# Latent attention in a decoder block: the order of the score maxima and of the units

**Trace summary.** How to read it: one execution, slowest core, us unless ns; L and a number is a source line. 1 busy time by engine, 2 the same in 40 slices (tenths; PEclk the granted TensorE clock), 3 DMA queues, 4 the chain that set the end, 5 groups by cost and what they waited for, 6 DMA issues and landing times.

```text
span 2885.2 us, 43672 instructions
## 1 busy us (share of the span) xinstructions
PE 2721.5 (94%) x16662; PEld 1706.4 (59%) x16663; DVE 1395.0 (48%) x3906; ACT 1089.0 (38%) x2028; POOL 299.1 (10%) x457
## 2 busy tenths in 40 slices
PE   7999999999999999999999999989999999987998
PEld 4565665446565665455556565455556565457997
DVE  3434465644434466644333457643443565643443
ACT  3444232543444232543443332534442423531221
POOL 1000010122000010122000010122000010123111
PEclk9999996989999996999999997999999996988999
DMA  3000000001000000001000000001000000032111
GB/s 96 12 12 1 15 1 1 2 13 41 12 12 0 15 1 1 2 13 41 11 12 1 15 1 1 1 13 46 12 6 1 15 1 1 2 127 90 53 54 38
DMA packets 32425, 57.09 MB, mean 20 GB/s; under 512 B 6980, under 2 KB 23442, under 8 KB 31858
## 3 DMA queue, kind: packets, MB, share of 16 engines
q1 hardware_dynamic: 27490, 41.56, 4.5%
q0 software_dynamic: 4752, 13.02, 1.2%
HBM read 40.24 MB, written 14.32 MB: 19 GB/s over the span
## 4 chain that ended last, share of the span: by engine, by line
PE 87%; DVE 4%; ACT 3%; issue 3%; POOL 2%; DMA 0%; SPq 0%; DVEq 0%; ACTq 0%; POOLq 0%
PE ps L942 9%; PE ps L1189 9%; PE ps L1157 8%; PE ps L914 8%; PE ps L887 8%; PE ps L1207 6%; PE ps L872 5%; PE ps L932 5%; PE ps L1278 4%; PE ps L1292 4%; PE ps L897 4%; PE ps L1034 3%; PE ps L1052 2%; PE ps L843 1%; PE ps L1063 1%
## 5 line engine op out<-in xcount | busy, mean ns | idle before, releaser
L1157 PE MATMUL ps<-arena 32*128 32x512 f32 (+3 forms) x1536 | 482.6, 646 | 13.6 <-DVE arena L1552 10.2
L780 ACT ACTIVATE arena<-ps 128x1024 f32<-128x1024 f32 (+1 forms) x320 | 300.2, 938 | 458.1 <-PE ps L1189 457.5
L1380 DVE TENSOR_REDUCE neg_max<-ps 128x1 f32<-128x128 f32 (+7 forms) x256 | 193.9, 758 | 567.4 <-PE ps L917 567.2
L1189 PE MATMUL ps<-arena 32*128 32x256 f32 (+1 forms) x2560 | 402.5, 426 | 0.0
L942 PE MATMUL ps<-arena 128*128 128x512 f32 (+3 forms) x768 | 319.9, 504 | 5.0 <-ACT arena L698 0.9
L1189 PEld LDWEIGHTS ps<-arena 32*128 32x128 f32 x2560 | 241.6, 206 | 137.2 <-issue 108.0
L698 ACT ACTIVATE arena<-ps 128x512 f32<-128x512 f32 (+3 forms) x384 | 188.0, 490 | 297.2 <-PE ps L932 295.1
L914 PE MATMUL ps<-arena 128*128 128x512 f32 (+3 forms) x768 | 290.7, 489 | 4.4 <-ACT arena L707 4.4
L1157 PEld LDWEIGHTS ps<-arena 32*128 32x128 f32 x1536 | 196.2, 219 | 75.3 <-DVE arena L1562 23.5
L887 PE MATMUL ps<-turned_t,arena 128*128 128x512 f32 x512 | 228.8, 600 | 1.1 <-ACT turned_t L669 1.1
L1547 DVE TENSOR_REDUCE arena<-ps 128x1 f32<-128x512 f32 x256 | 167.0, 686 | 127.6 <-PE ps L1157 127.3
(11 more groups left out here) (215 smaller groups left out, 3822.5 us busy)
## 6 DMA issues: line engine op xcount, KB each, us to landing
arena<-in_w_qkv SPq DMA_DIRECT2D x32, 384.0 KB, 3.0
arena<-in_w SPq DMA_DIRECT2D x2, 4096.0 KB, 16.9
xin<-in_x SPq DMA_DIRECT2D x5, 1024.0 KB, 5.6
xres_ids<-sorted_res SPq DMA_DIRECT2D x35, 129.0 KB, 2.2
xin<-sorted_rows SPq DMA_DIRECT2D x35, 128.0 KB, 2.0
w_out<-in_w_out SPq DMA_DIRECT2D x1, 1024.0 KB
out<-xin,out_row POOLq DMA_INDIRECT x35, 2.8
sorted_res<-xin SPq DMA_DIRECT2D x4, 129.0 KB, 2.5
```

Of the source, the lines that this page charges most:

```text
L780: nc.scalar.activation(mprobs_t[n % BUFS][:, 2 * pair:2 * pair + 2, 0:QUARTER + more], ps[:, bank:bank + 2, 0:QUARTER + more], ACT.Exp).th ...
L1157: nc.tensor.matmul(ps[:, MAX_BANK[m], 0:n], q_heads_t[rows_j, g, t * P:(t + 1) * P], k_heads_t[rows_j, g, c * BANK:c * BANK + n], start=Tr ...
L1189: last = nc.tensor.matmul(ps[:, 3 + j, kb * QUARTER:kb * QUARTER + n_q], k_heads_t[rows_j, g, keys_at:keys_at + P], q_heads_t[rows_j, g, ( ...
L1380: nc.vector.tensor_reduce(neg_max[:, par, t:t + 1], ps[:, buf:buf + 2, :].rearrange("p a n -> p (a n)")[:, 0:n], AX.X, ALU.max, negate=Tru ...
```

**Old kernel.**

| what | value |
|---|---|
| median of three runs | 2880.3 us |
| the profiled execution's own time | 2886.93 us |
| its span in the profile | 2885.2 us |
| TensorE busy, matmuls | 2721.5 us (94%) |
| VectorE busy | 1395.0 us (48%) |
| ScalarE busy | 1089.0 us (38%) |
| GpSimd busy | 299.1 us (10%) |
| mean granted TensorE clock | 0.943 |
| chain that ended last, TensorE's share | 87% |

**Reference program.**

```python
q = (x @ Wq.T).reshape(b, t, N_HEADS, HEAD_DIM).transpose(0, 2, 1, 3)
latent = layernorm(x @ Wdkv.T, ln_g, ln_b)
k = (latent @ Wuk.T).reshape(b, t, N_HEADS, HEAD_DIM).transpose(0, 2, 1, 3)
v = (latent @ Wuv.T).reshape(b, t, N_HEADS, HEAD_DIM).transpose(0, 2, 1, 3)
q = apply_rope(q)
k = apply_rope(k)
scores = jnp.einsum('bhqd,bhkd->bhqk', q, k) / np.sqrt(HEAD_DIM)
scores = jnp.where(causal, scores, -jnp.inf)
attn = jax.nn.softmax(scores, axis=-1)
out = jnp.einsum('bhqk,bhkd->bhqd', attn, v).transpose(0, 2, 1, 3).reshape(b, t, D_MODEL)
```

**Patch.** The units are walked in another order: first quarters 0 and 1 of all four groups, then quarters 2 and 3. 16 chunks run ahead of the first item, where it was 54. Two chunks go on running inside each half of an item; ahead of an item, further chunks are issued in fours until six chunks of the next unit have been issued. Counted through by the new plan, that is four ahead of items 1, 4, 7, 10, 15, 22 and 29, and eight ahead of item 12. Seven banks serve the first 12 slots, then three. The statistics and scales of the next sequence's rows are taken in two halves, behind units 9 and 10, where it was one piece at units 12 and 13.

```diff
--- before.py
+++ after.py
@@ -67,7 +67,7 @@
 BUFS = 4
 
 QUARTER = T // 4
-UNITS = [(g, q) for g in range(NG) for q in range(4)]
+UNITS = [(g, 2 * half + q) for half in range(2) for g in range(NG) for q in range(2)]
 FIRST_CHUNK = [0]
 FIRST_ITEM = [0]
 for _, q_ in UNITS:
@@ -76,8 +76,9 @@
 CHUNKS, ITEMS = FIRST_CHUNK[-1], FIRST_ITEM[-1]
 MAX_SLOTS = CHUNKS + len(UNITS)
 TURN_LEAD, TAKE_LEAD = 3, 4
-ALONE = FIRST_CHUNK[4]
-ISSUED = ALONE + 6
+WIDE = 12
+ISSUED = 16
+LEAD = 6
 
 
 def unit_of(firsts, n):
@@ -114,7 +115,7 @@
     taken |= {turn_count(u, TURN_LEAD): turn_count(u, TAKE_LEAD) + 1 for u in range(len(UNITS))}
     banks, needs, last = [], [], {}
     for m in range(MAX_SLOTS):
-        bank = m % 7 if m < ALONE else m % 3
+        bank = m % 7 if m < WIDE else m % 3
         banks.append(bank)
         needs.append(taken[last[bank]] if bank in last else None)
         last[bank] = m
@@ -123,12 +124,30 @@
 
 MAX_BANK, MAX_NEEDS = plan_banks()
 K_BANK = (0, 1, 6, 7)
-XP_AFTER = tuple(ALONE + 12 * t + 6 for t in range(NT))
+NEXT_STATS = (9, 10)
+XP_AFTER = tuple(60 + 12 * t for t in range(NT))
+
+
+def plan_chunks():
+
+    before, issued = [], ISSUED
+    for n in range(ITEMS):
+        ahead = n if n < FIRST_ITEM[-2] - 1 else FIRST_ITEM[-2]
+        wanted = min(FIRST_CHUNK[unit_of(FIRST_ITEM, ahead) + 1] + LEAD, CHUNKS)
+        while issued < wanted:
+            issued = min(issued + GROUP, CHUNKS)
+        before.append(issued)
+        issued = min(issued + GROUP, CHUNKS)
+    return before
+
+
+ISSUED_BEFORE = plan_chunks()
+LAST_TURN = FIRST_ITEM[-2] - 1
 
 
 def chunks_by(n, block):
 
-    return min(ISSUED + 2 * (2 * n + block + 1), CHUNKS)
+    return min(ISSUED_BEFORE[n] + 2 * (block + 1), CHUNKS)
 
 
 def item_of(n):
@@ -545,9 +564,9 @@
                 nc.gpsimd.tensor_tensor(out, x, y, op).then_inc(pool_step, 1)
                 pool.wait_ge(pool_step, step())
 
-            def self_scales(step, b, use):
-
-                for h in range(2):
+            def self_scales(step, b, use, halves=range(2)):
+
+                for h in halves:
                     var, u, v, s2 = part(mv[:, :, 1], h), part(tmp1, h), part(tmp2, h), part(scale2, h)
                     pool.wait_ge(stats_ready, norm_count(b, use, h))
                     combine(step, u, var, part(c_eps5, h), ALU.add)
@@ -610,9 +629,9 @@
                                             channel_multiplier=-1).then_inc(mdiag_done, 1)
 
                 for u in range(len(UNITS)):
-                    if u == 12:
-                        self_scales(step, b, NORM_NEXT)
                     keep_causal(u)
+                    if u in NEXT_STATS:
+                        self_scales(step, b, NORM_NEXT, [NEXT_STATS.index(u)])
 
 
                 for h in range(2):
@@ -1218,12 +1237,14 @@
                     turn_keys(use)
                 chunks(6, ISSUED)
                 pe.wait_ge(kt_taken, b * (2 * NG) + 2 * NG)
-                pe.wait_ge(ms_taken, b * MAX_SLOTS + chunk_count(ALONE - 1, TAKE_LEAD) + 1)
+                pe.wait_ge(ms_taken, b * MAX_SLOTS + WIDE)
                 issued = ISSUED
                 for n in range(ITEMS):
-                    if issued == CHUNKS and chunks_by(n - 2, 1) < CHUNKS:
-                        turn_max(len(UNITS) - 1)
+                    chunks(issued, ISSUED_BEFORE[n])
+                    issued = ISSUED_BEFORE[n]
                     for pair in range(2):
+                        if n == LAST_TURN and pair == 1:
+                            turn_max(len(UNITS) - 1)
                         item_scores(n, pair, issued, chunks_by(n, pair))
                         issued = chunks_by(n, pair)
                         if n >= 2:
@@ -1566,10 +1587,9 @@
                     for u in range(len(UNITS)):
                         if s == turn_at(u, TAKE_LEAD):
                             take_max(u)
-                            if u == 13:
+                            if u in NEXT_STATS:
                                 dve.wait_ge(x_in, b * 16 + 32)
-                                for h in range(2):
-                                    row_stats(step, xin, h)
+                                row_stats(step, xin, NEXT_STATS.index(u))
                     max_chunk(s)
                     if s in XP_AFTER:
                         t = XP_AFTER.index(s)
```

**Forecast.** The prediction took TensorE to bound the latent stage: about 155 us if the clock holds (2700 in all), 195 at half clock in the short items (2860). Some 22 us gained in each of four sequences gave 2790 us, 8 in 10 2710-2885.

**After the run.** New time over old: 1.0115, so slower.

The changed kernel takes 2922.07 us (median of 11 runs, 2884.0 to 2940.99) against 2879.17 us of the kernel before (13 runs beside it): the ratio is 1.0115, with a 95% interval of 1.008 to 1.0151, so it is slower, by some 43 us. The ratio leaves out two runs in a slower state, of 2938.68 and 2940.99 us. Over the runs of the changed kernel time and granted clock go together: 2884.0 us at a mean clock of 0.950, 2913 at 0.939, 2917 at 0.937, 2922 at 0.935.

What follows compares the result with a forecast made beforehand.

Steps and rivals of the forecast that it cites:

- The stage is bound by TensorE, at its start by TensorE at half clock.: Latent stage: TensorE bounds it, in its first quarter at half clock; 1,730 matmuls, 150 us at 87 ns, took 200.
- The number of chunks without an item hardly changes: 54 before, 16 + 36 after. What moves is where they stand.: Latent stage: of 40 us of chunks alone, some 10 stay at the start; the others move ahead of later items.
- The remaining 1,150 take 100 us.: Matmuls of a latent stage behind the twelve short items: 100 us, at 87 ns each.
- The short part takes 55 us at full clock, 95 at half, and some 75 as it would be half and half.: Start and twelve short items, 88 chunks: VectorE 53 us; TensorE's 580 matmuls 50 us at 87 ns, 95 at half clock.
- VectorE would stay tight there.: Short part: VectorE needs 53 us, each unit's turn waits for it, so the clock falls for about half of it.
- At most 50 us a stage can go.: Each sequence's latent stage: it took 200 us against 150 at 87 ns a matmul, so 50 us at most can go.
- The norm in two parts removes two gaps and their falls.: Next norm: removes two gaps with 0.52 and 0.07 us of TensorE work in 2 us; contained in the 100 us.
- The way to slower: Sparse short part: clock falls, stays low for 28 us of long items; 208 us a stage, 2912 us; slower 0.16.

**Why the prediction was wrong.**

The forecast was 2790 us with a range of 2710 to 2885, and faster at 0.72; measured were 2922 us, slower. The main cause: the new plan lets chunks run without items in groups of four and eight all through the stage, and behind 14 of the 21 groups that it reaches at full clock TensorE falls to half clock. Over its four latent stages the profiled changed kernel spends 303.8 us at 0.50 where the kernel before spent 238.9; half of the difference, 32 us, is lost by it, of the 37 us between the two profiled executions. With only the norm taken in halves the kernel before spends 208.2 us, all of it at the start of the stages; the changed kernel spends the same 208.2 us there, and 95.6 us more in falls behind the groups. With 54 chunks alone at the start, and so no such groups, but the same new order and the same norm, it spends 143.3 us, and the kernel takes 2842.9 us.

- *The stage is bound by TensorE, at its start by TensorE at half clock.* Right, and confirmed by the changed kernel's own runs, 2884 us at a mean clock of 0.950 to 2922 at 0.935.
- *"The number of chunks without an item hardly changes: 54 before, 16 + 36 after. What moves is where they stand."* Right, but the forecast then gave the groups no price of their own: those at the later, long items stood in a term at full clock, with nothing for a fall behind each. Where they stand was the price: with 32 alone in place of 16, and so no groups among the short items, the ratio to the kernel before went from 1.0115 to 1.0007; with 54 alone, and so none at the wide units either, to 0.9895.
- *"The remaining 1,150 take 100 us."* This term for the matmuls behind the twelve short items, at full clock throughout, is the step that failed most. The count was right (1,153 in the trace), but the stretch from the first scores of item 12 on took 122 to 124 us in each stage, 23 us more, or some 90 in four stages. Half is the clock: 88.8 us at half clock behind the groups ahead of the wide units (quarters 2 and 3), 22 us a stage, cost 11. The other half is the unit price: 87 ns per matmul came from one window of 20 us, and the later stretch at full clock ran at 99 ns (546 in 54 us).
- *The short part takes 55 us at full clock, 95 at half, and some 75 as it would be half and half.* The bounds were nearly kept, the middle was not: the first scores of item 12 came after 72, 97, 97 and 82 us, 87 in the mean.
- *VectorE would stay tight there.* In the second sequence it was busy for 32 of the 78 us at half clock, and TensorE for 76. At that clock TensorE is the slower one by far.
- *At most 50 us a stage can go.* Too much: less half of their time at half clock, the stages of before come to 170 us each (682 / 4, an estimate), not 150, so 30 us a stage were to be had. The best run here, with 54 chunks alone and one fall of the clock in each stage, took 188.
- *The norm in two parts removes two gaps and their falls.* Right in kind: alone, on the kernel before, it took 2860.2 us in place of 2876.1. In the changed kernel the first half's statistics happen to stand ahead of the first chunk of the group at item 15, and in the second sequence one gap came back with a fall (0.50 us of matmuls in 2 us).
- *The way to slower: the clock falls in the short part and stays low into the long items, 208 us a stage, 2912 us.* It came out at 210 us and 2922, but that the numbers are so near is in part luck: the clock came back ahead of the long items in every stage (at items 2, 11, 11 and 6) and fell again at them.

The link from sparse groups to the clock was tested by itself: with a dense matmul put behind each chunk that runs without an item, the fall at the start went in three of four stages, and only one of the later falls was left in these (64.8 us at half clock in place of 303.8), though the added work, which lengthened a stage by some 42 us of full-clock time, made that kernel slower (2971 us). That TensorE's waits for late maxima are the main cost is excluded: in the four stages the changed kernel is without a matmul for 23.3 us, against 37.6 before and 16.9 with the norm alone in halves.

Two runs bound what is shown of the groups. With the old order of units and the new plan of chunks (2885.8 us) the groups ahead of items 6, 16 and 26 brought no fall, and that plan's loss stood in the rest at full clock (706.1 us against 669.4 with the norm alone), not in the clock. And with the groups dissolved into the items, three chunks in a half (3055.8 us), the clock still fell once behind full clock in two stages, where the matmuls per 2 us went from 20 to 11 though no chunk ran without an item.

The Trainium skill, page "TensorE: Matmul & The Clock Gate", describes in its section "A second HAM failure mode: psum-queue depth-cycling" a kernel whose short pauses between groups of matmuls make the gate swing back and forth. The trace agrees in the swinging, with four or five falls in each stage of the changed kernel, but not in the pauses: ahead of one of these falls TensorE was busy for 7.76 of 8 us.

What stays open is why the first stretch at half clock lasts 10, 78, 78 and 41 us in the four stages of one execution. It was shorter with four chunks in an item and 32 or 54 chunks alone, 24 to 41 us, and longer with six in an item, when the groups were dissolved into the items, 82 to 147 us. That the share of chunks holds the clock down would fit this, but the last run also changed which rows work side by side, so it isn't shown. Nor was it followed why the groups lengthen a stage even at full clock, under the new order by 2 us (687.0 us in four stages with 16 alone, 680.0 with 54), under the old one by 9.

**What to carry to other kernels.**

In this kernel the work that fills only part of the array was cheapest in one lump at the start and thinly, two chunks to half an item, inside the items; three to a half were far worse. Cut into groups between dense stretches it cost the clock, in the changed kernel, at 13 of the 16 places ahead of long items (four in each of four stages), for 3 to 11 us each. Before work is moved out of a stretch at half clock, look whether the new places are as sparse, and read matmuls per window, kind by kind, beside the busy share. When one part of a change helps (the norm, 0.6%) and another hurts (the plan of chunks, 2.2% under the new order), time each by itself.

**What the runs showed of the hardware that was not expected.**

TensorE stayed at 0.50 for 78 us while it was busy for 76.25 of them, and in the run with three chunks in half an item for 147 us with 145.00 busy (69.11 and 75.89). The Trainium skill, "TensorE: Matmul & The Clock Gate", section "What's actually happening", says that "the default state is throttled, and activity releases the throttle"; in these stretches the granted clock stayed at 0.50 although the profile has TensorE busy for 98% and 99% of them, so the profile's busy share doesn't tell whether the clock comes back.

A fall came without a long gap too. Ahead of item 22 of the changed kernel's third sequence TensorE was busy for 7.76 of the 8 us in which the clock went, with 26 matmuls in the first 2 us and 16 to 19 in each 2 us behind them.

One and the same program, with the same instructions in each of its four stages, had the clock back at items 2, 11, 11 and 6 in one execution. The runs that its ratio counts took 2884 to 2923 us at mean clocks from 0.950 to 0.935, and the two left out took longer still, while the kernel with only the norm changed stayed within 0.7 us of itself in four runs. What sets the item at which the clock comes back was not followed.
